# Feed-forward stage: the down projection slice by slice behind the gate and up products

## The edit

Each slice's part of the down projection now runs right behind the gate and up products of the next slice, and adds into four PSUM banks, one for each token tile, which stay open over the 16 slices of a half. The hidden values are kept for three slices, not 16. The down weights have two buffers, loaded from SyncE's queue with a wait for the low part of the slice two before. ScalarE's order in a slice changes with it. The residual adds of the first half move behind slice 16 on VectorE.

```diff
+    HS = 3
...
-        h_hi = sb("f_h_hi", [P, NF, HALF], F32R)
-        h_lo = sb("f_h_lo", [P, NF, HALF], F32R)
+        h_hi = sb("f_h_hi", [P, HS, HALF], F32R)
+        h_lo = sb("f_h_lo", [P, HS, HALF], F32R)
...
-        wdraw = sb("f_wdraw", [P, D])
+        wdraw = [sb(f"f_wdraw{i}", [P, D]) for i in range(2)]
+        y_ps = [ps(f"f_y{i}") for i in range(4)]
...
+        def weighted(eng, n):
+
+            if n >= 0 and n % NF == NF - 1:
+                eng.wait_ge(y_mm, 4 * (n // NF + 1))
+            elif n >= 0:
+                eng.wait_ge(d_mm, n + 1 - (n + 1) // NF)
...
+                for f in range(2):
+                    sp.dma_start(wdraw[f][:], keep["wd_spill"][:, f, :]).then_inc(wd_in[f], 16)
                 for n in range(2, 2 * NF):
                     sp.wait_ge(wlo_done, n - 1)
                     sp.dma_start(wraw[n % 2][:], io["w_up_gate"][n % NF]).then_inc(w_in[n % 2], 16)
-                    if n == NF + 2:
+                    if n < NF:
+                        sp.wait_ge(wdlo_done, n - 1)
+                        sp.dma_start(wdraw[n % 2][:], keep["wd_spill"][:, n, :]).then_inc(wd_in[n % 2], 16)
+                    if n == NF + 4:
...
-                def load_down(f):
-                    if f >= 1:
-                        act.wait_ge(wdlo_done, f)
-                    nc.scalar.dma_start(wdraw[:], keep["wd_spill"][:, f, :]).then_inc(wd_in, 16)
+                def high(n):
+                    act.wait_ge(h_done, n + 1)
+                    weighted(act, n - HS)
+                    nc.scalar.copy(h_hi[:, n % HS, :], h[:, n % 2, :]).then_inc(hhi_done, 1)
...
                 high_w(0)
-                act.wait_ge(scales_done, 1)
+                act.wait_ge(scales_done, 2)
+                for n in range(2 * NF):
+                    if n + 1 < 2 * NF:
+                        high_w(n + 1)
+                    if n >= 1:
+                        high(n - 1)
+                    if n < NF:
+                        high_down(n)
+                    gate(n)
+                high(2 * NF - 1)
...
+                for n in range(2 * NF):
+                    if n < NF:
+                        low_down(n)
+                    product(n)
+                    low(n)
+                    if n == NF:
+                        result(0)
+                result(1)
...
+                def down(n):
+                    f, s = n % NF, n % HS
+                    pe.wait_ge(hlo_done, n + 1)
+                    pe.wait_ge(wdlo_done, f + 1)
                     for t in range(4):
-                        n = 4 * half + t
-                        if n >= 2:
-                            pe.wait_ge(y_done, n - 1)
+                        if n == NF:
+                            pe.wait_ge(y_done, t + 1)
                         tok = slice(t * P, (t + 1) * P)
+                        pe.matmul(y_ps[t][:, :], h_hi[:, s, tok], wd_hi[:, f, :], start=f == 0, stop=False)
+                        pe.matmul(y_ps[t][:, :], h_hi[:, s, tok], wd_lo[:, f, :], start=False, stop=False)
+                        last = pe.matmul(y_ps[t][:, :], h_lo[:, s, tok], wd_hi[:, f, :], start=False, stop=f == NF - 1)
...
+                for n in range(2 * NF):
+                    hidden(n)
+                    if n >= 1:
+                        down(n - 1)
+                down(2 * NF - 1)
```

More of the change, by code:

```diff
@@ L1661, in sem, with ps @@
             return ctx.enter_context(nc.semaphore(name))
+        def ps(name):
+            return ctx.enter_context(nc.psum_tensor(name, [P, 512], F32))
         x, y_hi, y_lo = keep["x"], keep["y_hi"], keep["y_lo"]
@@ L1667, in build_ffn @@
         h = sb("f_h", [P, 2, HALF])
-        h_hi = sb("f_h_hi", [P, NF, HALF], F32R)
-        h_lo = sb("f_h_lo", [P, NF, HALF], F32R)
+        h_hi = sb("f_h_hi", [P, HS, HALF], F32R)
+        h_lo = sb("f_h_lo", [P, HS, HALF], F32R)
         scales = sb("f_scales", [P, 2, NF])
         sud = sb("f_sud", [P, NF])
-        g_ps = [ctx.enter_context(nc.psum_tensor(f"f_g{i}", [P, 512], F32)) for i in range(2)]
-        u_ps = [ctx.enter_context(nc.psum_tensor(f"f_u{i}", [P, 512], F32)) for i in range(2)]
-        y_ps = [ctx.enter_context(nc.psum_tensor(f"f_y{i}", [P, 512], F32)) for i in range(2)]
         wd_hi = sb("f_wd_hi", [P, NF, D], F32R)
         wd_lo = sb("f_wd_lo", [P, NF, D], F32R)
-        wdraw = sb("f_wdraw", [P, D])
-        wd_in = sem("f_wd_in")
+        wdraw = [sb(f"f_wdraw{i}", [P, D]) for i in range(2)]
+        g_ps = [ps("f_g0"), ps("f_g1")]
+        u_ps = [ps("f_u0"), ps("f_u1")]
+        y_ps = [ps(f"f_y{i}") for i in range(4)]
+        wd_in = [sem("f_wd_in0"), sem("f_wd_in1")]
         wdhi_done, wdlo_done = sem("f_wdhi_done"), sem("f_wdlo_done")
@@ L1682, in build_ffn @@
         gate_done, h_done, hhi_done, hlo_done = sem("f_gate_done"), sem("f_h_done"), sem("f_hhi_done"), sem("f_hlo_done")
-        y_mm, y_done, stored = sem("f_y_mm"), sem("f_y_done"), sem("f_stored")
+        d_mm, y_mm, y_done, stored = sem("f_d_mm"), sem("f_y_mm"), sem("f_y_done"), sem("f_stored")
         out_t = out.rearrange("b l d -> (b l) d").rearrange("(t p) d -> p t d", p=P)
[L1686 to L1691, removed]
+        def weighted(eng, n):
[3 more added lines that the diff above has]
+                eng.wait_ge(d_mm, n + 1 - (n + 1) // NF)
         with nc.Block() as block:
@@ L1713, in _ @@
                     pool.wait_ge(whi_done, n + 1)
+                    if n >= 2:
+                        pool.wait_ge(u_mm, n - 1)
                     pool.tensor_tensor(wlo[n % 2][:].rearrange("p a c n -> p (a c n)"), wraw[n % 2][:],
@@ L1724, in high_w, with gate @@
                     nc.scalar.copy(whi[n % 2][:].rearrange("p a c n -> p (a c n)"), wraw[n % 2][:]).then_inc(whi_done, 1)
-                def load_down(f):
-                    if f >= 1:
-                        act.wait_ge(wdlo_done, f)
-                    nc.scalar.dma_start(wdraw[:], keep["wd_spill"][:, f, :]).then_inc(wd_in, 16)
+                def gate(n):
+                    act.wait_ge(g_mm, n + 1)
+                    if n >= 2:
+                        act.wait_ge(hlo_done, n - 1)
+                    nc.scalar.activation(h[:, n % 2, :], g_ps[n % 2][:, :], ACT.Silu, scale=scales[:, 1, n % NF:n % NF + 1]
+                                         ).then_inc(gate_done, 1)
@@ L1731, in high_down @@
+                def high(n):
+                    act.wait_ge(h_done, n + 1)
+                    weighted(act, n - HS)
+                    nc.scalar.copy(h_hi[:, n % HS, :], h[:, n % 2, :]).then_inc(hhi_done, 1)
                 def high_down(f):
-                    act.wait_ge(wd_in, 16 * (f + 1))
-                    nc.scalar.copy(wd_hi[:, f, :], wdraw[:]).then_inc(wdhi_done, 1)
+                    act.wait_ge(wd_in[f % 2], 16 * (f // 2 + 1))
+                    nc.scalar.copy(wd_hi[:, f, :], wdraw[f % 2][:]).then_inc(wdhi_done, 1)
@@ L1766, in _, with product @@
                 dve.wait_ge(scales_done, 2)
-                def low(half, f):
-                    n = half * NF + f
+                def product(n):
+                    f = n % NF
+                    dve.wait_ge(u_mm, n + 1)
+                    dve.wait_ge(gate_done, n + 1)
+                    dve.scalar_tensor_tensor(out=h[:, n % 2, :], in0=u_ps[n % 2][:, :], scalar=scales[:, 0, f:f + 1],
+                                             in1=h[:, n % 2, :], op0=ALU.mult, op1=ALU.mult).then_inc(h_done, 1)
@@ L1770, in low @@
+                def low(n):
                     dve.wait_ge(hhi_done, n + 1)
-                    if half:
-                        dve.wait_ge(y_mm, 4)
-                    dve.tensor_tensor(h_lo[:, f, :], h[:, n % 2, :], h_hi[:, f, :].bitcast(F32), ALU.subtract).then_inc(hlo_done, 1)
+                    weighted(dve, n - HS)
+                    dve.tensor_tensor(h_lo[:, n % HS, :], h[:, n % 2, :], h_hi[:, n % HS, :].bitcast(F32), ALU.subtract).then_inc(hlo_done, 1)
                 def low_down(f):
@@ L1776, in low_down @@
                     dve.wait_ge(wdhi_done, f + 1)
-                    dve.tensor_tensor(wd_lo[:, f, :], wdraw[:], wd_hi[:, f, :].bitcast(F32),
+                    dve.tensor_tensor(wd_lo[:, f, :], wdraw[f % 2][:], wd_hi[:, f, :].bitcast(F32),
                                       ALU.subtract).then_inc(wdlo_done, 1)
[L1780 to L1796, removed]
@@ new lines, in result @@
+                def result(half):
+                    for t in range(4):
+                        dve.wait_ge(y_mm, 4 * half + t + 1)
+                        dve.tensor_tensor(x[:, 4 * half + t, :], y_ps[t][:, :], x[:, 4 * half + t, :], ALU.add).then_inc(y_done, 1)
+                for n in range(2 * NF):
[5 more added lines that the diff above has]
+                        result(0)
@@ L1798, in _, with hidden @@
+                result(1)
             @block.tensor
             def _(pe):
[L1800 to L1813, removed]
+                def hidden(n):
```

(19 more changed lines are left out.)

## The program it belongs to

```python
n = SU_ug.shape[0]
x = input.reshape(-1, n)
x = fwht(x * SU_ug) / SCALE
x_up = x @ W_up.T * (Wscale_ug[:INTER] * SCALE)
x_gate = x @ W_gate.T * (Wscale_ug[INTER:] * SCALE)
x = jax.nn.silu(x_gate) * x_up
x = fwht(x * SU_dp) / SCALE
x = x @ W_down.T * (Wscale_dp * SCALE)
```

## Where the time went without the edit

| what | value |
|---|---|
| median of three runs | 2274.59 us (2271.82 to 2275.13) |
| profiled execution, its own time | 2271.76 us |
| its span | 2270.0 us |
| mean granted TensorE clock | 0.972 |
| TensorE matmul busy (PE) | 2169.3 us, 96% |
| TensorE weight load busy (PEld) | 1792.8 us, 79% |
| VectorE (DVE) busy | 863.3 us, 38% |
| ScalarE (ACT) busy | 947.4 us, 42% |
| GpSimd (POOL) busy | 783.7 us, 35% |
| mean DMA rate | 51 GB/s |

### One profiled run, no edit

How to read it: one execution, slowest core, us unless ns; L and a number is a source line. 1 busy time by engine, 2 the same in 40 slices (tenths; PEclk the granted TensorE clock), 3 DMA queues, 4 the chain that set the end, 5 groups by cost and what they waited for, 6 DMA issues and landing times. The chain is left out here.

```text
span 2270.0 us, 51006 instructions
## 1 busy us (share of the span) xinstructions
PE 2169.3 (96%) x21341; PEld 1792.8 (79%) x21344; DVE 863.3 (38%) x2303; ACT 947.4 (42%) x1716; POOL 783.7 (35%) x603
## 2 busy tenths in 40 slices
PE   7999999999999999999999999999999667689999
PEld 6788888888888888888888888888887436467887
DVE  4343333333333343343333333333334476534121
ACT  3344453536262635352626253544445324344140
POOL 4433443344233433442434243333431005033140
PEclk9999999999999999999999999999999875799999
DMA  4111112011110111112111111111110400033120
GB/s 158 39 38 56 36 41 66 30 43 49 48 54 20 49 48 54 34 36 61 40 35 54 43 49 34 45 56 36 41 34 13 177 1 2 23 107 126 48 91 19
DMA packets 70997, 115.39 MB, mean 51 GB/s; under 512 B 47184, under 2 KB 48848, under 8 KB 68464
## 3 DMA queue, kind: packets, MB, share of 16 engines
q1 hardware_dynamic: 67216, 105.79, 14.7%
q10 hardware_dynamic: 3552, 6.34, 0.8%
HBM read 103.69 MB, written 8.42 MB: 49 GB/s over the span
## 5 line engine op out<-in xcount | busy, mean ns | idle before, releaser
L458 ACT ACTIVATE b_kT<-b_kv,b_kb 128x366 f32<-128x366 f32 (+2 forms) x320 | 169.9, 531 | 656.4 <-PE b_kv L820 648.8
L818 PE MATMUL b_kv<-b_hi,w_hi 128*128 128x366 f32 (+2 forms) x1280 | 428.7, 335 | 14.7 <-DVE w_lo L676 14.7
L819 PE MATMUL b_kv<-b_lo,w_hi 128*128 128x366 f32 (+2 forms) x1280 | 399.6, 312 | 0.0
L820 PE MATMUL b_kv<-b_hi,w_lo 128*128 128x366 f32 (+2 forms) x1280 | 397.8, 311 | 0.0
L598 DVE COPY b_V<-b_kv 122x512 f32<-122x512 f32 (+2 forms) x208 | 143.9, 692 | 588.8 <-PE b_kv L842 413.4
L840 PE MATMUL b_kv<-w_hi,b_hi 128*122 128x512 f32 (+2 forms) x832 | 353.6, 425 | 0.0
L642 DVE CUSTOM_DVE_ANT_0 b_S<-b_s,b_rb 128x366 f32<-128x366 f32 (+2 forms) x640 | 276.3, 488 | 194.1 <-PE b_s L951 192.5
L842 PE MATMUL b_kv<-w_hi,b_lo 128*122 128x512 f32 (+2 forms) x832 | 329.1, 396 | 0.0
L841 PE MATMUL b_kv<-w_lo,b_hi 128*122 128x512 f32 (+2 forms) x832 | 328.9, 395 | 0.0
L818 PEld LDWEIGHTS b_kv<-b_hi,w_hi 128*128 128x128 f32 x1280 | 242.2, 189 | 62.9 <-issue 56.1
L488 ACT ACTIVATE b_S<-b_S,b_nm,b_rq 128x1344 f32<-128x1344 f32 (+1 forms) x256 | 268.0, 1052 | 1.1
(11 more groups left out here) (199 smaller groups left out, 3049.8 us busy)
## 6 DMA issues: line engine op xcount, KB each, us to landing
b_raw<-in_ctx_txt SPq DMA_DIRECT2D x48, 732.0 KB, 4.2
f_wraw<-in_w_up_gate SPq DMA_DIRECT2D x32, 512.0 KB, 3.6
b_raw<-in_ctx_img SPq DMA_DIRECT2D x16, 516.0 KB, 3.6
b_raw<-in_ctx_txt SPq DMA_DIRECT2D x16, 512.0 KB, 3.8
b_spare<-in_q_w SPq DMA_DIRECT2D x7, 1024.0 KB, 5.9
b_spare<-in_w_down SPq DMA_DIRECT2D x8, 512.0 KB, 5.3
wd_spill<-b_spare SPq DMA_DIRECT2D x8, 512.0 KB, 5.9
f_wdraw<-wd_spill ACTq DMA_DIRECT2D x16, 256.0 KB, 3.4
```

The lines of the kernel that those rows point to most:

```text
L458: nc.scalar.activation(kT[:, oc, 0:n], k_ps[:, 0:n], ACT.Identity, bias=bias).then_inc(k_done, 1)
L818: pe.matmul(out, w_hi[:, w, c, o], h[:, c, :], start=c == 0, stop=False)
L819: pe.matmul(out, w_hi[:, w, c, o], l[:, c, :], start=False, stop=False)
L820: last = pe.matmul(out, w_lo[:, w, c, o], h[:, c, :], start=False, stop=c == C - 1)
```

## Expected

The prediction took TensorE to set the feed-forward stage's time. Its sum was 2274.6 - 5.5 (waits) - 1.0 (down matmuls' pace) + 1.6 (end stores) = about 2269.7 us, range 2265.5 to 2273.

## Timing with the edit

Change in run time: -0.3%.

| what | before | after |
|---|---|---|
| median | 2274.28 us (7 runs, 2271.58 to 2276.46) | 2266.0 us (7 runs, 2264.12 to 2266.8) |
| ratio | | 0.997, 95% interval 0.9958 to 0.9982 |
| profiled execution, its own time | 2271.76 us | 2266.66 us |
| its span | 2270.0 us | 2264.9 us |
| VectorE busy | 863.3 us | 906.1 us |

The interval is 4.1 to 9.6 us of 2274.28. The two traces differ by 5.1 us, and all of it lies in the feed-forward stage.

The account below looks back on a forecast made before the run.

Parts of the forecast that it names:

- TensorE bounds the stage and has gaps in the first half alone: Feed-forward stage: TensorE sets the time, no gap in the second half's gate and up products; 5.5 us removable in the first.
- the down weights' path causes them: Feed-forward first half: preparing down weights in each slice delays TensorE; 4.6 to 7.0 us can go, 5.5 taken.
- mixing gives the chain 8 us to hide in: First-half slices: 12 down matmuls behind each 24 give the preparation chain some 8 us instead of 5.4; all 5.5 goes.
- mixing might give back 1 us of the down matmuls' slower pace: Down projection: 184 matmuls at 0.233 us each; mixing gives back up to 2.6 us if the lone phase slows them, 1 counted.
- four stores at the end cost 1.6 us: Kernel's end: four last token tiles' stores overlap, 0.7 us apart, where one 256 KB store took 2.45 us; 1.6 us more.
- the gate and up weights' loads, queued behind a wait, could hold TensorE: Feed-forward, 16 slices: transfers behind the down weights' wait hold TensorE 0.6 us each, adding 9.6, about 2279 us; slower: chance 0.06.

## Looking back

### Why the prediction came near, and where it was off

The forecast was 2269.7 us with a range of 2265.5 to 2273; measured were 2266.0, half a microsecond above the range's lower end and 0.3% below the 2274.28 of before (interval of the gain 0.18 to 0.42%). The main cause of the gain is that four gaps of TensorE closed in the first half of the feed-forward stage. Before, the down weights' slices were prepared through one buffer, and ScalarE held the next gate and up weights while it waited for VectorE to free the buffer and for the transfer to refill it. At every third slice TensorE then stood for 1.1 to 1.4 us, and these gaps cost 5.8 us in all.

- That TensorE bounds the stage and has gaps in the first half alone: right. The gaps were 4.6 us by the waits and 5.8 us by the starts of the matmuls. For each gap the 12 matmuls behind it take 0.14 us more. Another 0.16 us is hidden because the wait is counted from the end of the last matmul's record, 0.39 us after its start, where without a gap the next one starts after 0.227. The forecast took 5.5, and all 5.8 went: after the stage's start TensorE waits for nothing. One reading was wrong. The forecast put TensorE's 9.8 us of waits down to the low part of the down weights, but the row names the low part of the gate and up weights, which was late because ScalarE was held by the down weights.
- That the down weights' path causes them: right, and shown. With two buffers for them alone, and the down projection still at the end of each half, the gaps went and the kernel took 2265.47 us, where the kernel before took 2270.99 in the same series: ratio 0.9976 (0.9966 to 0.9987). In that kernel ScalarE still waited 24.8 us for VectorE (17.5 before) and no longer for the transfer (20.1 before), so the wait for the transfer is the part that made the difference. Each gap of before also follows a slice in which VectorE's subtraction, met by GpSimd's, took 2.89 us in place of 0.69. With two buffers that meeting came seven times and made no gap; whether the gaps would also go with one buffer and no meeting is open.
- That mixing gives the chain 8 us to hide in: true, but not enough by itself. With the new order of matmuls, one buffer and ScalarE's old order of preparation the kernel took 2271.41 us, ratio 1.0004 (0.9992 to 1.0016), and its stage was 1.7 us shorter instead of 5.2: the four gaps went, and 15 waits of 0.15 us for the down weights' low part came, each with slower matmuls behind it, 3.5 us in all. With the new order on ScalarE too, but one buffer, it took 2266.67 us, ratio 0.9979 (0.997 to 0.9988). The change's gain needs either the second buffer, or the mixed slices together with the preparation's new order. The forecast didn't see that ScalarE's new order was a part on which the sum hung.
- That mixing might give back 1 us of the down matmuls' slower pace: this term of the sum missed. Down matmuls start 0.233 us apart at the end of each half in the kernel before and 0.233 apart in the mixed slices (2.80 us for 12); the 0.233 goes with them wherever they stand. Mixing cost time instead: the 12 gate matmuls behind a down group take 2.74 us, not 2.72, 0.6 us over 30 slices. The measured term is +0.6, not -1.0.
- That four stores at the end cost 1.6 us: this term missed too. The last matmul starts 3.6 us before the span's end in both kernels (2266.40 of 2270.0 and 2261.28 of 2264.9). The four stores are issued within 2.4 us, each landed 2.0 us after its issue like a lone one, and the DMA engines moved 361 to 381 GB/s, which is what 256 KB each 0.7 us need. The estimate let four times the bytes lengthen the tail, but in this trace each transfer kept up with the 0.7 us between issues, and the stores' remaining time overlapped.
- That the gate and up weights' loads, queued behind a wait, could hold TensorE: it didn't happen; no such wait is in the trace.

The two wrong terms, -1.0 and +1.6, add up to +0.6, and so do the measured ones, +0.6 and 0. That the forecast gain of 4.9 us lies near the 5.2 us of the stage is partly this luck. With 5.8 us of gaps closed the stage is 5.2 us shorter, and the traces differ by 5.1. The median moved by 8.3, which the forecast did not foresee. The other 3 us are not explained by the change as far as the traces show. The stages before the feed-forward run at a granted clock that differs from one execution to the next, and a second profile of the unchanged kernel reached the feed-forward 2.9 us later than the first. In the series of 29 executions of the unchanged kernel the 16 with a mean granted clock of 0.972 took 2270.3 to 2271.9 us, the four with 0.969 took 2273.5 to 2274.3, and the four with 0.977 took 2263.6 to 2266.5. The seven executions of the changed kernel all had 0.972 or 0.973; the five with 0.972 have a median of 2266.04 us, 5.7 below the 2271.76 of the profiled execution of before, which had 0.972 too. That the seven executions behind the 2274.28 held more with a lower clock is likely but not shown, as the clock of most of them isn't on record.

VectorE's and GpSimd's subtractions also meet in the kernel after, and there the meeting costs nothing. VectorE's subtraction of two operands in SBUF, 512 columns, takes 0.69 us alone, and 2.48 or 2.89 in nearly all cases in which GpSimd's started first; GpSimd's stays at 2.3 to 2.4. In the changed kernel this hits the hidden values' low part in 30 of 32 slices:

```profile
2017.75 2.40 POOL L1725 TENSOR_TENSOR f_wlo<-f_wraw,f_whi 128x1024 fp32r<-128x1024 f32 x1 [5.86 <-ACT f_whi L1735]
...
2018.22 2.48 DVE L1784 TENSOR_TENSOR f_h_lo<-f_h,f_h_hi 128x512 fp32r<-128x512 f32 x1 [0.90 <-ACT f_h_hi L1747]
```

VectorE ends at 2020.70, 0.55 us after GpSimd's 2020.15. That is where VectorE's busy time grew, from 863.3 to 906.1 us; TensorE waits for none of it. The Trainium skill, page "SBUF — State Buffer", section "SBUF: two separate sides", says that a VectorE operation with two SBUF inputs and a GpSimd operation that reads SBUF contend for one port pair, and that the later one is blocked until the first has ended. The traces agree: in the kernel before VectorE's 2.89 us subtraction also ends 0.54 us after GpSimd's, which had started 0.07 us ahead of it.

The Trainium skill, page "Trainium Kernel Development and Optimization", section "Best Practices", says that consistent bubbles can mean that SBUF or PSUM ran out. The gaps 17.7 us apart, at every third slice, fit it: the 16 slices of hidden values left too little of SBUF for a second buffer of its own, and the down weights had one. The kernel with two buffers shows that space was no hard bound, as its second buffer shares a place that is written last. Keeping three slices frees 13 of 16, 52 KB of each partition (two tiles of 13 x 512 x 4 bytes), which is what made room for the second.

### What to carry to other kernels

A gap that returns at a fixed number of slices, short and small, can point to a preparation chain that in some slices is longer than the slice; follow the in-order engine in it to the step that waits for a transfer, and try one more buffer first: here two buffers in a small edit gave as much as the whole restructuring. When work is mixed into a loop to make slack, ask at once what the mixed-in work reads and when that is ready; here the wrong order of preparation gave 3.5 us of the 5.2 back. And a store that takes 2 us alone may be mostly latency: the four at the end of the changed kernel, 0.7 us apart, cost no more than one. It doesn't always hold: the four stores of the first half, 0.6 us apart and beside a 512 KB load of weights, landed 3.2 to 3.7 us after their issue.

### What the hardware showed that was not expected

Back-to-back matmuls of the same shape (128 x 128 weights, 512 columns, full granted clock) start 0.227 us apart in the gate and up products and 0.233 apart in the down projection, in every kernel run here, whether the down projection is mixed in or not. The 12 gate matmuls behind a down group take 2.74 us in place of 2.72. The runs don't say why. After each wait of more than a microsecond the next 12 matmuls took 2.85 us in place of 2.72, at an unchanged granted clock of 1.00. And a 64-column subtraction on VectorE that takes 0.21 to 0.23 us alone took 2.42 us each time it met GpSimd's, so that making it shorter gained nothing.
